# The end of an attention stage reordered, with the first expert tile inside it

### What does this kernel compute?

```python
q, k, kg = x @ Wq, x @ Wk * SCALE, x @ Wg1 @ Wg2      # 16 heads of 4
v, gate = x @ Wv, silu(x @ Wg + bg)                   # 16 heads of 8
state = state * exp(log_sigmoid(kg) / 16) + k * v     # along the tokens
o = q . state                                         # normed per head
x = layernorm(x + gate * o @ Wo)
logits = x @ gate_w.T                                 # 8 experts
w_topk, sel = top_k(logits, 2); w_topk = softmax(w_topk)
y_e = silu(x @ w1[e]) @ w2[e]                         # hidden width 512
x = layernorm(x + sum of w_topk * y_e over the two)
```

### What was edited?

- VectorE builds the first table before the positions of unit 14 are used, not after. It copies the first tile's weights between the head sums and the head norm of the last unit, and splits the first tile's rows after the last unit's gate.
- TensorE turns the first tile's rows and multiplies them within the last unit's work; tiles 0 and 1 are turned in banks 3 and 2, the count goes to another bank.
- The weights' difference moves from VectorE at the end of the attention stage to GpSimd at its start, and the rounding copies on ScalarE from units 12 to 15 to units 1 and 2.
- The padding is stored after the first 4 row loads, not after 45.
- In each turn of the loop VectorE sums up the slots of unit s-2 earlier.

```diff
+        def turned_bank(s, k):
+            return ps[:, 3 - k if k in (0, 1) else 4 + 3 * s.par, :]
 # sync
-            steps(sp, 0, RB, FULL, FULL - 1, RB, load_rows)
+            for k in range(RB):
+                load_rows(Step(0, k, RB), k)
             sp.wait_ge(pad_sb, 1)
             for e in range(E):
...
+            steps(sp, RB, RB, FULL, FULL - 1, RB, load_rows)
 # gpsimd, before the scatters
+            for e in range(0, E, 2):
+                pool.wait_ge(w1hi_sb, e // 2 + 1)
+                nc.gpsimd.tensor_tensor(w1lo[:, e:e + 2, :], w1s[:, e:e + 2, :], w1hi[:, e:e + 2, :].bitcast(F32),
+                                        ALU.subtract).then_inc(w1lo_sb, 1)
 # scalar
-                if k is not None and UNITS - E // 2 <= k < UNITS:
-                    split_lead(2 * (k - UNITS + E // 2))
+                if k in (1, 2):
+                    for e in range((k - 1) * E // 2, k * E // 2, 2):
+                        split_lead(e)
 # tensor, after the loop
             positions(before, UNITS - 2, kbank[:, 0:TL * E])
             residual(last, UNITS - 1)
             turn_o(last, UNITS - 1)
+            pe.wait_ge(gate_sb, UNITS)
+            pe.wait_ge(kv_sb, UNITS * G)
+            turn_rows(Step(0, 0, RB), 0)
             project_o(last, UNITS - 1)
-            positions(last, UNITS - 1, kbank[:, 0:TL * E])
+            hidden(Step(0, 0, RB), 0)
+            turn_rows(Step(0, 1, RB), 1)
+            positions(last, UNITS - 1)
...
             def bodyb(s, k):
+                if k == 1:
+                    pe.wait_ge(pad_sb, 1)
+                if k == 2:
+                    pe.wait_ge(y_sb, UNITS * TL)
                 turn_rows(s + 1, kn)
                 hidden(s, k)
                 outputs(s - 1, k1)
-            steps(pe, 0, RB, ...)
+            steps(pe, 1, RB, ...)
 # vector, in the loop
                 apply_gate(s - 1, k1)
+                slots(s - 2, k2)
                 scan(s, k, 3)
...
                 top_logits(s - 1, k1)
-                slots(s - 2, k2)
                 layer_aggr(s - 1, k1)
 # vector, after the loop
             mask_sums(before, UNITS - 2)
-            slot_terms(before, UNITS - 2, kbank[:, 0:TL * E])
-            slots(before, UNITS - 2)
             dve.wait_ge(early_sb, 1)
             blocks(False)
             passed(FULL)
             places(0, FULL)
             ranges(0, FULL)
+            slot_terms(before, UNITS - 2, kbank[:, 0:TL * E])
+            slots(before, UNITS - 2)
+            head_sum(last, UNITS - 1)
+            dve.wait_ge(w1lo_sb, E // 2)
+            copy_weights(Step(0, 0, RB), 0)
+            head_apply(last, UNITS - 1)
             link(v.tensor_tensor(used[:], ntf[:], tend[:], ALU.subtract))
...
-            head_sum(last, UNITS - 1)
-            split_rest(0)
-            head_apply(last, UNITS - 1)
-            split_rest(2)
             apply_gate(last, UNITS - 1)
-            split_rest(4)
+            split_rows(Step(0, 0, RB), 0)
             layer_stats(last, UNITS - 1)
...
-            split_rest(6)
             dve.wait_ge(cnt_ps, 1)
...
-            copy_weights(Step(0, 0, RB), 0)
-            split_rows(Step(0, 0, RB), 0)
```

More of the change, by code:

```diff
@@ L260, in build @@
         const_in = sem("const_in")
-        expert_in = sem("expert_in")
+        w1_in, expert_in = sem("w1_in"), sem("expert_in")
         dump_in = sem("dump_in")
@@ L327, in _ @@
                 load_x(Step(0, k, XB), k)
-            sp.dma_start(w1s[:], w1.rearrange("e d f -> d e f")).then_inc(expert_in, 16)
+            sp.dma_start(w1s[:], w1.rearrange("e d f -> d e f")).then_inc(w1_in, 16)
             for e in range(E):
@@ L525, in split_lead @@
             def split_lead(e):
-                act.wait_ge(expert_in, 16 * (1 + E))
+                act.wait_ge(w1_in, 16)
                 nc.scalar.activation(w1hi[:, e:e + 2, :], w1s[:, e:e + 2, :], ACT.Copy).then_inc(w1hi_sb, 1)
@@ L781, in turn_rows @@
                     wait(pe, bx_sb, (s.n - 1) * 2)
-                    turn(ps[:, 4 + 3 * s.par, :], lambda t: xl[:, s.of(RB), t, 0:D], ST, bx_ps)
+                    turn(turned_bank(s, k), lambda t: xl[:, s.of(RB), t, 0:D], ST, bx_ps)
             def hidden(s, k):
@@ L812, in outputs @@
                 mm.then_inc(yo_ps, 1)
-            pe.wait_ge(table_sb, 2)
-            turn_rows(Step(0, 0, RB), 0)
+            last, before = Step(UNITS // XB - 1, XB - 1, XB), Step(UNITS // XB - 1, XB - 2, XB)
+            positions(before, UNITS - 2, kbank[:, 0:TL * E])
+            residual(last, UNITS - 1)
+            turn_o(last, UNITS - 1)
+            pe.wait_ge(gate_sb, UNITS)
+            pe.wait_ge(kv_sb, UNITS * G)
+            turn_rows(Step(0, 0, RB), 0)
+            project_o(last, UNITS - 1)
+            hidden(Step(0, 0, RB), 0)
+            turn_rows(Step(0, 1, RB), 1)
+            positions(last, UNITS - 1)
+            pe.wait_ge(carry_sb, UNITS + 1)
+            nc.tensor.matmul(tbank[:, 0:E], tri_b[:, 1, :], mask[:, UNITS % 2, TL, :], start=True, stop=True
+                             ).then_inc(cnt_ps, 1)
             def bodyb(s, k):
                 k1, kn = (None,) * 2 if k is None else (k - 1, k + 1)
+                if k == 1:
+                    pe.wait_ge(pad_sb, 1)
+                if k == 2:
+                    pe.wait_ge(y_sb, UNITS * TL)
                 turn_rows(s + 1, kn)
@@ L823, in bodyb @@
                 outputs(s - 1, k1)
-            steps(pe, 0, RB, FULL - 1, FULL + RB - 1 - (FULL - 1) % RB - 1, RB, bodyb)
+            steps(pe, 1, RB, FULL - 1, FULL + RB - 1 - (FULL - 1) % RB - 1, RB, bodyb)
             steps(pe, FULL + RB - 1 - (FULL - 1) % RB, FULL + RB - 1 - (FULL - 1) % RB, TILES - 1, TILES + 1, RB, bodyb)
@@ L860, in log_sigmoid_d @@
                                            op1=ALU.subtract).then_inc(lsd_sb, 1)
[L862 to L866, removed]
             def keys_values(s, k, g):
@@ L1057, in _, with copy_weights, split_rows @@
             steps(dve, *SA, body)
+            def copy_weights(s, k):
+                if not has(k, 0, TILES):
+                    return
+                e = dve.value_load(exp_i[0:1, bass.ds(s.n, 1)], min_val=0, max_val=E - 1)
+                wait(dve, h_ps, (s.n - 1) * 2)
+                v.tensor_copy(wb1[:, s.par, 0, :], w1hi[:, bass.ds(e, 1), :].rearrange("p a f -> p (a f)"))
+                v.tensor_copy(wb1[:, s.par, 1, :], w1lo[:, bass.ds(e, 1), :].rearrange("p a f -> p (a f)")
+                              ).then_inc(bw_sb, 1)
+            def split_rows(s, k):
+                if not has(k, 0, TILES):
+                    return
+                bank = turned_bank(s, k)[:, 0:TS]
+                dve.wait_ge(bx_ps, s.n + 1)
+                wait(dve, h_ps, (s.n - 1) * 2)
+                v.tensor_copy(xb[:, s.par, 0, :], bank).then_inc(bx_sb, 1)
+                dve.wait_ge(bx_sb, s.n * 2 + 1)
+                v.tensor_tensor(xb[:, s.par, 1, :], bank, xb[:, s.par, 0, :].bitcast(F32), ALU.subtract
+                                ).then_inc(bx_sb, 1)
             n = [0]
@@ L1130, in _ @@
             top_experts(last, UNITS - 1)
+            layer_shift(last, UNITS - 1)
             one_hots(last, UNITS - 1)
-            layer_shift(last, UNITS - 1)
             masks(last, UNITS - 1)
@@ L1135, in _ @@
             mask_sums(last, UNITS - 1)
-            slot_terms(last, UNITS - 1, kbank[:, 0:TL * E])
+            slot_terms(last, UNITS - 1)
             slots(last, UNITS - 1)
-            split_rest(6)
             dve.wait_ge(cnt_ps, 1)
-            v.tensor_tensor(padi[:], dbank[:, 0:E], iota_e[:, 1, :], ALU.add).then_inc(pad_sb, 1)
-            link(v.tensor_scalar(cnti[:], dbank[:, 0:E], float(TS - 1), None, ALU.add))
+            link(v.tensor_scalar(cnti[:], tbank[:, 0:E], float(TS - 1), None, ALU.add))
+            v.tensor_tensor(padi[:], tbank[:, 0:E], iota_e[:, 1, :], ALU.add).then_inc(pad_sb, 1)
             dve.wait_ge(table_sb, 2)
-            dve.wait_ge(w1lo_sb, E // 2)
             def late_table(k):
@@ L1163, in late_table @@
                     dve.wait_ge(table_sb, 4)
[L1166 to L1185, removed]
             def fields(s, k):
```

### What does the profiler show before the change?

How to read it: one execution, slowest core, us unless ns; L and a number is a source line. 1 busy time by engine, 2 the same in 40 slices (tenths; PEclk the granted TensorE clock), 3 DMA queues, 4 the chain that set the end, 5 groups by cost and what they waited for, 6 DMA issues and landing times. The chain is left out here.

```text
span 574.4 us, 13874 instructions
## 1 busy us (share of the span) xinstructions
PE 505.1 (88%) x3431; PEld 409.2 (71%) x3432; DVE 430.0 (75%) x1488; ACT 329.2 (57%) x746; POOL 303.6 (53%) x296
## 2 busy tenths in 40 slices
PE   5799999999999999655999999999969999992892
PEld 2366666666666666454999999999969999992330
DVE  1799999999999999977866666666626666660595
ACT  1566666666666777523555555555525555552287
POOL 0000766666666666667766666666635566664021
PEclk9999999999999999975999999999979999997797
DMA  8400111111111111122322222222332222212795
GB/s 291 146 20 19 57 57 56 57 57 57 56 56 56 56 39 37 40 60 63 91 79 83 74 78 74 80 82 74 107 98 60 74 75 70 78 46 66 281 345 186
DMA packets 41279, 49.96 MB, mean 87 GB/s; under 512 B 7039, under 2 KB 29828, under 8 KB 41248
## 3 DMA queue, kind: packets, MB, share of 16 engines
q1 hardware_dynamic: 32608, 32.60, 18.8%
q0 software_dynamic: 8640, 17.00, 9.0%
HBM read 27.19 MB, written 23.29 MB: 88 GB/s over the span
## 5 line engine op out<-in xcount | busy, mean ns | idle before, releaser
L411 POOL DMA_INDIRECT expert_rows<-yres,slot x128 | 144.8, 1131 | 133.4 <-ACT yres L535 56.1
L426 POOL DMA_INDIRECT expert_out<-yo,fdst x142 | 150.7, 1061 | 95.3 <-ACT yo L589 71.4
L808 PE MATMUL ps<-w2s,kv 128*128 x1136 | 139.1, 277 | 0.0
L808 PEld LDWEIGHTS ps<-w2s,kv 128*128 128x128 f32 x1136 | 133.8, 193 | 0.0
L637 PE MATMUL ps<-xs,wx 128*128 128x512 f32 x256 | 124.2, 610 | 3.1 <-DVE soft L859 1.7
L793 PE MATMUL ps<-xb,state_r 128*128 128x256 f32 x852 | 120.7, 291 | 2.4 <-DVE xb L1184 2.4
L793 PEld LDWEIGHTS ps<-xb,state_r 128*128 128x128 f32 x852 | 107.7, 193 | 2.8 <-DVE xb L1184 2.8
L577 ACT ACTIVATE kv<-ps 128x512 f32<-128x512 f32 x142 | 84.9, 598 | 28.1 <-PE ps L793 13.4
L589 ACT ACTIVATE yo<-ps,fw 128x128 f32<-128x128 f32 x142 | 44.4, 364 | 90.9 <-PE ps L808 90.9
L677 PEld LDWEIGHTS ps<-others_c,state 128*128 128x128 f32 x512 | 60.8, 199 | 27.2 <-DVE state L892 25.3
L882 DVE TENSOR_TENSOR_SCAN state<-dec,kv 128x512 f32<-128x512 f32 x64 | 77.9, 1219 | 0.7 <-ACT dec L472 0.3
(11 more groups left out here) (129 smaller groups left out, 583.7 us busy)
## 6 DMA issues: line engine op xcount, KB each, us to landing
xl<-expert_rows SPq DMA_DIRECT2D x71, 131.0 KB, 2.1
xs<-x SPq DMA_DIRECT2D x16, 256.0 KB, 2.8
state<-expert_out SPq DMA_DIRECT2D x16, 256.0 KB, 4.7
w1s<-expert_out SPq DMA_DIRECT2D x16, 256.0 KB, 5.4
out<-yres SPq DMA_DIRECT2D x16, 256.0 KB, 3.3
expert_out<-yo,fdst POOLq DMA_INDIRECT x142, 2.3
w1s<-w SPq DMA_DIRECT2D x1, 2048.0 KB, 10.3
w2s<-w SPq DMA_DIRECT2D x8, 256.0 KB, 5.8
```

The costliest lines, as they stand in the source:

```text
L411: pool.indirect_dma_start(out=rows, out_offset=bass.IndirectOffsetOnAxis(ap=slot[:, s % 2, m:m + 1], axis=0), in_=yres[:, s * TL + t, :], ...
L426: pool.indirect_dma_start(out=ybuf, out_offset=bass.IndirectOffsetOnAxis(ap=fdst[:, s.of(RB), t:t + 1], axis=0), in_=yo[:, s.of(RB), t, :] ...
L808: mm = nc.tensor.matmul(ps[:, 5 + s.par, t * P:(t + 1) * P], hb[:, s.par, f, t * P:(t + 1) * P], w2s[:, bass.ds(e, 1), f, :].rearrange("p ...
```

### How long did it take before?

| | us |
|---|---|
| median of 3 runs (lowest, highest) | 575.27 (574.19, 576.41) |
| the profiled execution, device time | 576.29 |
| its span in the trace | 574.4 |
| TensorE matmul busy | 505.1 |
| VectorE busy | 430.0 |
| ScalarE busy | 329.2 |
| GpSimd busy | 303.6 |

### What happened to the run time?

The kernel now needs 1.1% less time.

The kernel after takes 569.25 us (median of 4 runs, 568.34 to 569.94), against 575.49 us of the kernel before beside it: a ratio of 0.9892, with a 95% interval of 0.9868 to 0.9917, that is 6.2 us less. The profiled executions took 568.34 us (span 566.3) and 576.29 us (span 574.4).

What follows compares the result with a forecast made beforehand. VectorE was taken to set the attention loop's pace, and TensorE to be full from about 274 us. 575.3 us, less 6.5 for the reordered end, plus 1 for doubled rounding copies, gave about 569.5 us, range 565.5 to 574.

Steps and rivals of the forecast that it cites:

- the reordered end of the attention stage: End of attention stage: first table built in VectorE's idle time, tile 0 run earlier; second tile's matmuls start 6.5 us earlier.
- moving the split of the expert weights: Attention loop, units 1 and 2: doubled ScalarE rounding copies cost about 1 us; GpSimd subtractions, some 3.3 us each, cost nothing.
- the place of the padding stores: Expert stage's row loads: the later padding stores were said to have slack, with no term in the sum.
- the clock's recovery should cost what it cost before: TensorE at the start of the expert stage: recovering from the low clock takes no extra time after the change.
- the named way to end slower: Attention loop: 13 us of GpSimd subtraction stall VectorE for their whole length, giving 582 us; slower overall had chance 0.07.

### Why was the prediction right in the time, and wrong in the sum?

Forecast were 569.5 us, with 565.5 to 574 as the range, and the time was 569.25 us. That the total held was luck: the sum was 6.5 us won by the reordered end of the attention stage and 1 us lost by moving the split of the expert weights. In the traces the reordered end won 5.1 us, the moved split lost 4.3 us, and the place of the padding stores, which stood in the sum with nothing, won 7.9 us.

**The main cause is the place of the padding stores, which the prediction set aside.** It took TensorE as full from about 274 us on, and of the stores it said only that they have slack. Before the change they had none. The queue issued its DMAs in the order in which they stand in the kernel, and the eight stores stood between the loads of tiles 44 and 45: 8.21 us of issue and then 2.3 us of waiting for their landing, while TensorE uses up a tile in 3.42 us and had the rows of only two more tiles at hand. TensorE waited 5.25 us, until 424.6 us, and came back at a lower granted clock (0.50 from 424 to 428 us, where it had been 1.00 before the wait), so that tile 45's first matmuls started 7.9 us behind the pace. Moving the padding alone in the kernel before gave 567.86 us against 575.71 us, a ratio of 0.9882 (0.9839 to 0.9925). The whole change with the padding put back late took 573.71 us, a ratio of 0.9979 (0.9953 to 1.0006), which cannot be told from no change. The page of before had shown the stall: its group of the transposes of the loaded rows had 6.2 us of idle time, 5.3 of it released by the load of rows, and TensorE's row of 40 slices dipped to 6 in mid-stage.

```profile
PE   5799999999999999655999999999969999992892
...
L633 PE MATMUL ps<-setup_c,xl 128*128 128x128 f32 x142 | 28.0, 282 | 6.2 <-DMA xl<-expert_rows 5.3
```

The prediction looked only at the end of the attention stage.

**The reordered end: the mechanism was right, the size went two ways.** The forecast was that the first table goes into VectorE's 3.57 us of idle time, that tile 0's matmuls run inside the last unit, and that tile 1's then start 6.5 us earlier. Counted from the last unit's head matmuls, the head sums came 4.4 us earlier (forecast 3.8) and tile 1's matmuls 9.1 us earlier. But "the clock's recovery should cost what it cost before" failed: tile 1's first and tile 0's next matmuls took 2.90 and 3.21 us at a granted clock of 0.50 and 0.52 (269 to 272 and 272 to 275 us), where before they took 2.05 and 1.95 us at 0.85 (272 to 275 us), so that by tile 2 the gain was 7.0 us. Some 0.8 us of it is VectorE's subtraction of the weights that no longer stands there: with only the split moved, the stretch from the last unit's head matmuls to tile 2 took 31.12 us instead of 31.95. Then a new wait of 1.72 us for tile 4's rows, behind the early padding, left 5.1 us.

**The moved weight split was sized at 1 us and cost 4.3 us in the loop.** The forecast was that GpSimd subtracts at no cost and ScalarE's doubled copies take 1 us. The four subtractions took 2.36 us each on GpSimd (estimated at 3.3 us), and VectorE, which has no idle time there, waited for them. This was the named way to end slower (GpSimd's subtractions stall VectorE for their whole length), in part: not for all 9.4 us of subtraction, but for as long as an operation with both inputs in SBUF stood at its head. In the changed kernel the one-hot comparison, which marks each token's experts, took 1.84 us instead of 0.22, and units 2 and 3 lost 2.4 and 1.9 us. With ScalarE's copies alone moved, the loop lost 0.46 us and the kernel took 575.68 us, the same as before; with the subtractions on GpSimd as well, 578.33 us, a ratio of 1.0062 (1.0034 to 1.009). The Trainium skill says in "SBUF — State Buffer", section "Who interferes with whom", that a VectorE instruction with two SBUF inputs contends with a GpSimd instruction that reads SBUF, and that the port pair the two engines share is an exclusive lock. The traces agree: the comparison ended within 0.1 us of the subtraction's end, and the operation with an input in PSUM kept its 0.68 us beside the same subtraction.

**Summed up**, by matching matmuls in the two profiled executions: +4.3 us (moved split, all but some 0.5 us of it GpSimd's subtractions), +0.6 us (units 3 to 15), -7.0 us (reordered end), +1.9 us (tile 4's wait), -7.9 us (padding): -8.0 us, where the medians give -6.2 us, since the two profiled executions lie 0.9 us below and 0.8 us above their medians. A start that was 1.6 us later and an end that was 1.7 us shorter cancel; kernels with the same instructions there differed by up to 1.2 and 2.1 us. The parts other than the padding thus nearly pay for each other: in the sum of the trace they are worth +4.3 + 0.6 - 7.0 = -2.1 us, and the changed kernel without the padding's move measured 2.0 us below the one before, which is not clear of noise.

What stays open: the reordered end was not run by itself, so its 7.0 us are read from traces only. Nor is the cause settled of the 0.6 us in units 3 to 15, about 0.05 us a turn. The kernel with GpSimd's subtractions, but without the earlier slot sums, needed 174.23 us there, the same as the kernel before, and the changed kernel with the padding late 174.87 us. That points to the earlier slot sums, but they were not tried alone.

### What carries over to other kernels?

Look for waits in the middle of a stage that seems to be full, and ask of every in-order queue what stands between two loads that must keep pace: here eight stores between two loads cost 7.9 us, more than the whole reordering beside them won, and the stall could be read off a single line of waits. A total that comes out right is no proof of its terms, so undo the parts one by one. Before work moves to GpSimd beside a full VectorE, look at which VectorE operations in that stretch read both inputs from SBUF.

### What did the runs show of the hardware that was not expected?

- Beside a GpSimd subtraction of 128x1024 (2.36 us), a VectorE comparison of 128x64 with both inputs in SBUF took 1.84 to 1.85 us instead of 0.21 to 0.22, and a difference of 128x4 took 0.91 us instead of 0.14. The profile books the wait as busy time: VectorE showed 14.00 us of 14 in that window, before and after.
- The same subtraction took 1.22 us on VectorE, so GpSimd needs 1.9 times as long.
- A 5.25 us idle stretch of TensorE in the middle of a full stage was followed by matmuls of 2.91 and 3.01 us, at a granted clock of 0.50 from 424 to 428 us, where 1.66 and 1.95 us at 1.00 are the rule, so the wait cost 7.9 us in all.
